# Two-layer gated SSM and expert-FFN block: first FFN's down products four steps behind, twelve places for spread expert weights

**Profile.** How to read it: one execution, slowest core, us unless ns; L and a number is a source line. 1 busy time by engine, 2 the same in 40 slices (tenths; PEclk the granted TensorE clock), 3 DMA queues, 4 the chain that set the end, 5 groups by cost and what they waited for, 6 DMA issues and landing times.

```text
span 150.5 us, 2256 instructions; the slowest of 8 cores (146.3 to 150.5 us)
## 1 busy us (share of the span) xinstructions
PE 129.8 (86%) x623; PEld 94.8 (63%) x623; DVE 121.5 (81%) x276; ACT 82.6 (55%) x179; POOL 92.4 (61%) x86
## 2 busy tenths in 40 slices
PE   6883677986797599976999999999999978999992
PEld 1451332442253398745878888888999535888892
DVE  0698999999998798996299999999965882868652
ACT  3278999999790122441345738475355322694440
POOL 4003497999982500004489999999996801099950
PEclk9999555699999999997799999999999999999999
DMA  4899999995302899623543437477283000000001
GB/s 126 181 307 365 340 329 337 342 359 160 120 25 81 255 357 320 246 38 85 159 108 98 108 75 88 90 114 135 30 101 114 4 0 2 0 0 4 0 0 35
DMA packets 11404, 21.21 MB, mean 141 GB/s; under 512 B 1760, under 2 KB 5632, under 8 KB 11392
## 3 DMA queue, kind: packets, MB, share of 16 engines
q1 hardware_dynamic: 11248, 20.94, 49.8%
q10 hardware_dynamic: 144, 0.13, 0.3%
HBM read 20.91 MB, written 0.16 MB: 140 GB/s over the span
## 4 chain that ended last, share of the span: by engine, by line
PE 47%; DVE 21%; DMA 11%; POOL 9%; issue 6%; ACT 2%; SPq 2%; DVEq 0%; POOLq 0%; ACTq 0%
PE ps_gu L1200 16%; PE ps_out L1241 7%; PE ps_gu L1215 7%; DVE state L1654 6%; PE ps_out L1257 4%; DMA ctx_t<-ctx_in 4%; DMA z_silu<-cw_far 3%; POOL state L668 3%; DVE state L1641 3%; POOL wide_hl L764 2%; DMA z_normed<-cw_far 2%; POOL hid L771 2%; DMA cw_far<-cw_t 2%; PE ps_b L1215 2%; PE ps_b L1084 2%
## 5 line engine op out<-in xcount | busy, mean ns | idle before, releaser
L1200 PE MATMUL ps_gu<-xn_next,wide_raw 128*128 128x256 f32 (+1 forms) x224 | 43.4, 343 | 0.5 <-ACT xn_next L857 0.5
L1200 PEld LDWEIGHTS ps_gu<-xn_next,wide_raw 128*128 128x128 f32 x224 | 36.9, 196 | 4.7 <-ACT xn_next L857 0.7
L1037 ACT ACTIVATE th<-ps_gu 128x256 f32<-128x256 f32 x29 | 11.2, 385 | 30.7 <-PE ps_gu L1200 26.0
L1241 PE MATMUL ps_out<-down_w,hid 128*128 128x256 f32 x88 | 22.6, 385 | 2.5 <-POOL hid L771 2.5
L764 POOL TENSOR_TENSOR wide_hl<-wide_raw,wide_hl 128x1024 fp32r<-128x1024 f32 x9 | 21.3, 2370 | 4.1 <-ACT wide_hl L857 2.3
L1666 DVE TENSOR_TENSOR_SCAN state<-ps_x,state 128x512 f32<-128x512 f32 x16 | 19.6, 1223 | 0.6
L1241 PEld LDWEIGHTS ps_out<-down_w,hid 128*128 128x128 f32 x88 | 15.7, 190 | 4.8 <-issue 3.1
L668 POOL TENSOR_TENSOR state<-state,c_now 128x1024 f32<-128x1024 f32 (+1 forms) x9 | 17.8, 1991 | 1.4 <-DVE state L1654 1.4
L1707 DVE SCALAR_TENSOR_TENSOR th<-th,ps_gu 128x256 f32<-128x256 f32 x29 | 11.9, 412 | 7.4 <-ACT th L1037 6.9
L771 POOL TENSOR_TENSOR hid<-hid,z_normed 128x256 f32<-128x256 f32 x9 | 6.5, 725 | 17.7 <-DVE hid L1616 16.4
L1654 DVE TENSOR_TENSOR_SCAN state<-ps_decay,state 128x1024 f32<-128x1024 f32 x7 | 16.0, 2280 | 0.0
(11 more groups left out here) (203 smaller groups left out, 233.5 us busy)
## 6 DMA issues: line engine op xcount, KB each, us to landing
wide_raw<-wide_in SPq DMA_DIRECT2D x20, 512.0 KB, 11.6
down_w<-down_in SPq DMA_DIRECT2D x20, 256.0 KB, 10.6
z_normed<-cw_far SPq DMA_DIRECT2D x5, 128.0 KB, 4.8
pack<-pack_in SPq DMA_DIRECT2D x2, 273.0 KB, 6.4
c_more<-c_far SPq DMA_DIRECT2D x1, 512.0 KB, 3.9
c_now<-c_far SPq DMA_DIRECT2D x1, 512.0 KB, 6.2
z_silu<-cw_far SPq DMA_DIRECT2D x6, 64.0 KB, 4.9
conv_w<-conv_in SPq DMA_DIRECT2D x2, 133.0 KB, 3.6
```

What stands on the lines that cost most here:

```text
L1200: mm = pe.matmul(gu_bank(arg)[:, out_cols], wide_raw[:, j, 1, first:first + P], xn_next[:, d, tokens], start=(d == 0), stop=(d == NH - 1))
L1241: mm = pe.matmul(ps_out[tile][:, 0:D], hid[:, arg % HID_PLACES, at:at + P], down_w[:, j, blk * D:(blk + 1) * D], start=(j == blk == 0), st ...
```

**Starting point.**

| what | value |
|---|---|
| time, median of 3 runs | 152.85 us (152.72 to 153.23) |
| profiled execution, its own time | 152.37 us |
| its span (first to last instruction), slowest core, core 5 | 150.5 us |
| spans of cores 0 to 7 | 146.3, 148.6, 148.9, 146.8, 148.0, 150.5, 146.3, 149.1 us |
| mean granted TensorE clock, cores 0 to 7 | 0.953, 0.954, 0.954, 0.952, 0.954, 0.943, 0.953, 0.951 |
| busy, core 5 | PE 129.8 us (86%), DVE 121.5 (81%), POOL 92.4 (61%), ACT 82.6 (55%) |
| first FFN's down products (L1241), core 5 | 88 matmuls, 60.9 to 117.5 us, 22.6 us busy, 2.5 us idle before them |
| chain that ended last | PE 47%, DVE 21%, DMA 11%, POOL 9%, issue 6% |

**Reference program.**

```python
# x (4,256,256), ctx_1024 (4,256,128); per layer a gated SSM block and a gated expert FFN
x = x + tanh(g_xattn[0]) * L0_xattn(ctx_1024, layernorm(x))     # 16-state scan, D_INNER 256
x = x + tanh(g_ffn[0])   * L0_ffn(layernorm(x))
x = x + tanh(g_xattn[1]) * L1_xattn(ctx_1024, layernorm(x))
x = x + tanh(g_ffn[1])   * L1_ffn(layernorm(x))

def L0_ffn(xf):                              # E=14 experts of 176 hidden units, shared 352, top 2
    logits = xf @ cls_w.T * silu(xf @ gate_w.T)
    scores = softmax(abs(logits))
    idx    = top_k(scores + extra_bias, 2)
    combine[t, idx] += 1 + scores * extra_scale            # (tokens, 14), zero elsewhere
    g = silu(einsum('td,efd->etf', xf, wg)); u = einsum('td,efd->etf', xf, wu)
    y = einsum('etd,te->td', einsum('etf,edf->etd', g * u, wd), combine)
    return y + silu(xf @ sg.T) * (xf @ su.T) @ sd.T
# L1_ffn: 16 experts of 128 hidden units, shared 256, weights normalised over the top 2
```

**Patch.** The down product of step m of the first FFN is ordered behind the gate and up products of step m+4 in place of m+3, for m from 2 to 16; those of steps 0 and 1 stay where they were, no down product follows step 5, and 17, 18 and 19 follow the last step's gate and up products. The hidden tiles get five places in place of four. The spread router weights get twelve places in place of four, the new ones in first-layer tiles that are no longer read, so the spread of step i waits for the weighing of step i-12. The loads of the second FFN's down weights are issued at other points of the sync queue's list.

```diff
@@ -85,7 +85,7 @@
 
 LAST_UNIT = NQ - 1
 
-HIDDEN_LAG, TURN_LAG, DOWN_LAG = (0, 1), 3, (3, 4)
+HIDDEN_LAG, TURN_LAG, DOWN_LAG = (0, 1), 3, (4, 4)
 HIDDEN_AT = {0: (0,), 1: (), 2: (), 3: (1,), 4: (2,), 5: (3, 4)}
 
 GATE_UNIT = 1
@@ -95,9 +95,9 @@
 LATE_AT = {0: "dt", 2: "dt_exp", 4: "z_norm"}
 
 TURNED_AT = {}
-DOWN_AT = ({21: (18, 19), 22: (20, 21)}, {11: (7, 8)})
+DOWN_AT = ({3: (0,), 4: (1,), 5: (), 21: (17, 18, 19), 22: (20, 21)}, {11: (7, 8)})
 HIDS = 3
-HID_PLACES = 4
+HID_PLACES = 5
 EARLY_PLACES = 6
 
 
@@ -120,7 +120,9 @@
 WEIGH_AT = {4: 2, 5: 3, 6: 4, 19: 19, 20: 20, 21: 21}
 WEIGH_AT.update({k: k - 1 for k in range(7, 19)})
 
-CW_PLACES = 4
+CW_PLACES = 12
+
+DOWN_NEXT_AT, LAST_DOWNS = {14: (0,), 15: (1,), 17: (2,), 19: (3,), 21: (4,)}, 5
 
 SCAN_STEP = 3
 DOWN_PLACES = 6
@@ -579,7 +581,9 @@
         cw_bank = ps_t[:, 0:L]
 
 
-        cw_now, cw3 = (z_normed[:, 0], z_normed[:, 1], z_silu[:, 0], z_silu[:, 1]), z_pick
+        cw_now = [place[:, t] for place in (z_normed, z_silu) for t in range(NH)]
+        cw_now += [place[:, 0, t] for place in (u, du, delta, skip) for t in range(NH)]
+        cw3 = z_pick
 
         def cw_parts(i):
 
@@ -728,15 +732,16 @@
             sp.dma_start(cw_far, cw_t[:]).then_inc(cw_stored, 16)
             sp.wait_ge(cw_stored, 16)
             for i in range(UNWEIGHED[-1] + 1, FIRST[1]):
-                if i % 2 and i >= 7:
-                    down_next((i - 7) // 2)
+                for j in DOWN_NEXT_AT.get(i, ()):
+                    down_next(j)
                 before = i - CW_PLACES
                 if before in BY_POOL:
                     sp.wait_ge(hid_by_pool, BY_POOL.index(before) + 1)
                 for rows, cols, e, tokens in cw_parts(i):
                     weights = cw_far[e:e + 1, tokens].broadcast_to([rows.stop - rows.start, tokens.stop - tokens.start])
                     sp.dma_start(cw_now[cw_place(i)][rows, cols], weights).then_inc(cw_s[cw_place(i)], 16)
-            down_next(NP[1] - 1)
+            for j in range(LAST_DOWNS, NP[1]):
+                down_next(j)
 
             sp.wait_ge(x_added, NH + 1)
             sp.dma_start(out, x_own[:]).then_inc(stored, 16)
```

**After the run.** Change in run time: -2.2%.

| | before | after |
|---|---|---|
| median | 152.83 us (151.09 to 154.89, 10 runs) | 149.17 us (148.60 to 149.89, 10 runs) |
| ratio, 95% interval | | 0.9779 [0.974, 0.9817] |
| profiled execution, its time and slowest span | 152.37, 150.5 us (core 5) | 148.85, 147.1 us (core 3) |
| spans, cores 0 to 7 | 146.3 to 150.5 us | 146.8, 146.0, 145.9, 147.1, 146.1, 146.7, 146.9, 146.8 us |

The account below looks back on a forecast made before the run. TensorE and VectorE were taken to share the bound, with one wait ahead separating the cores. Core 5 gains about 4.1 us, cores 0 and 6 stay near 146.3, so the slowest core loses about 3.8: 149.0 us, range 147.8 to 151.0.

Parts of the forecast that it names:

- The first wait sets the slowest core's span: First FFN, step 2's down product: core 5 waits 2.48 us for its weighing, core 0 hardly; core 0's span 4.2 us shorter.
- Step 6's gate and up products fill the wait, and VectorE's next step comes 4.1 us earlier: Ahead of step 2's down product: 1.73 us of products fill the wait, about 0.7 us stays; VectorE continues at 70.1 us.
- The low clock is part of the loss: Core 5 behind the wait: products take 3.30 us instead of 1.89 at clock 0.59; the remaining wait is too short for that.
- GpSimd moves less than PE, but the slack holds: GpSimd, full from 76 us, moves some 2.3 us earlier; the closest down product's slack goes from 0.56 to 1.3 us.
- The twelve places take away 2.2 us of waits on ScalarE: Near 110 to 115 us: twelve places for spread weights remove spread waits of 2.2 us on ScalarE.
- Rival: many spreads at once delay the first ones by 1.5 us: Ten or more spreads issued at once land the first 1.5 us later, wait and low clock stay: 153.6 us; slower 0.05.
- The total: Whole kernel: slowest core at 146.3 to 147.0 us, about 3.8 us less, time 149.0 us; faster 0.91.

**Why the time was forecast well, and what the forecast left out.**

A few words used here: a spread is the transfer that lays the router's weights of one step over the partitions, the weighing is GpSimd's multiplication of the hidden tile by them, and for steps 19 to 21 ScalarE copies the spread weights to PSUM and VectorE weighs.

The main cause of the gain is that two waits on the router's spread weights, one at the start and one at the end of the first FFN, are taken away together. With the lag of four and the fifth hidden place but four weight places and the old load points, the kernel took 153.16 us (ratio 0.9997 [0.9936, 1.0057]); with the twelve places and the new load points but lag three, 152.62 us (0.993 [0.9889, 0.9971]); with both, 149.17 us (0.9779 [0.974, 0.9817]). The traces of all eight cores say where, in us:

| kernel | PE's waits for GpSimd's weighing, by core | ScalarE's waits for the spreads of steps 19 to 21, by core | ratio |
|---|---|---|---|
| before | 0.3 to 2.5 | 0 to 4.1 | 1 |
| lag alone | 0 to 1.0 | 1.6 to 9.8 | 0.9997 |
| places and load points alone | 0.3 to 3.1 | 0 | 0.993 |
| after | 0 to 0.2 | 0 | 0.9779 |

(In the profiled execution of the lag alone the granted clock was low on some cores from some point after 112 us, 0.57 on core 3 from 116 to 124 us; on core 0, at 1.00 there, the copies wait 7.8 us.)

Point by point:

- **The first wait sets the slowest core's span.** Right. The prediction read that core 5 waited 2.48 us for step 2's weighing while core 0 hardly waited, and that its span was 4.2 us longer. Over the cores of the kernel before, the time at which GpSimd starts the first weighing all but orders the spans: 65.58 us gives 146.3, 65.88 gives 146.3, 66.34 gives 146.8, 67.00 gives 148.0, 67.34 gives 149.1, 67.40 gives 148.6, 68.21 gives 148.9 and 68.35 gives 150.5 us. After the change a core that starts it at 68.35 us has a span of 146.8 and one that starts it at 65.86 has 145.9 us: the arrival of the weights differs as before, and the span hardly follows it.
- **Step 6's gate and up products fill the wait, and VectorE's next step comes 4.1 us earlier.** Right: 3.9 us on core 5 (74.19 to 70.32 us). The wait expected to remain, 0.7 us, was 0 to 0.2 us. On core 0, where the weighing began at 68.35 us as it had on core 5 before, it was 0.24 us, since PE itself came to this place about 0.5 us later than core 5 had (step 0's down product at 61.54 against 61.02 us); on core 5 the weighing began at 68.04.
- **The low clock is part of the loss.** Right for core 5, where it was 0.59 from 70 to 74 us and is 1.00 after. What it weighs in the median is not separated, as a core whose clock falls has also waited long, but the spans point to a real share. In 25 executions of the kernel before, the slowest core had a mean clock of 0.944 or less 19 times, though only 82 of the 200 cores did; after the change it was 2 times of 12 (30 of 96 cores). With the places and load points alone it was 9 of 10, and the slowest core was there on average 1.5 us over the slowest of those at 0.951 or more. Where the clock was low is known only for the profiled executions. With the wait filled by eight matmuls of 1.89 us in all the clock stayed at 1.00 from 66 to 74 us and the kernel took 154.0 us (1.0053 [1.0012, 1.0094]); as the fill takes more than the 1.41 us that the low clock cost the eight gate and up matmuls on core 5 (3.30 against 1.89), this shows that filling does not pay, and not what the clock costs. The Trainium skill says in "TensorE: Matmul & The Clock Gate", section "Part 1: The HAM clock gate", that the clock depends on TensorE staying active; by that page the fill keeps the clock, and this trace agrees, with 1.00 on all eight cores.
- **GpSimd moves less than PE, but the slack holds.** Right in direction: it moved 2.9 us (2.3 expected), and step 15's down product had 1.75 us of slack (1.3 expected; the prediction's own terms, 0.56 us and a step of 2.7 less the 1.8 by which PE moves more than GpSimd, add up to nearer 1.5).
- **The twelve places take away 2.2 us of waits on ScalarE, a remark without a term in the sum.** This is the step that failed. The sum gave the whole gain to the lag and nothing to the places. GpSimd's work sets when four places come free, and GpSimd moves less than PE: with the lag alone the spread of step 19 was issued at 103.73 us, right behind step 15's weighing (103.69), reached its copy at 110.5, and ScalarE waited 5.83 us for it. The first wait came back at the end. Not all of it is the late issue: this spread took 6.8 us to its copy, where core 5 of the kernel before took 4.6 us (105.75 to 110.33), and why is open. Reading the row of the kernel before, where core 5 issues the last spread at 109.70 us and ScalarE waits for it until 115.37, the question to ask was what that row becomes when PE comes 4 us earlier and GpSimd 2.9.
- **The load points were not in the sum either.** With twelve places and the old points the kernel took 150.63 us (0.9833 [0.9779, 0.9888]), and ScalarE waited 3.2 to 6.1 us by core (not at all in the kernel after): on core 7 the load in front of step 19's spread waits for a down product until 100.27 us, and the spread goes out at 100.69. By the Trainium skill, "DMA: Bandwidth & Descriptors", section "Anatomy of one DMA — SWDGE (gpsimd) path", DMA engines do not wait on semaphores, the issuing sequencer does; the trace agrees, as the spread's issue follows the load's by 0.39 us although its place was free.
- **Rival: many spreads at once delay the first ones by 1.5 us.** It did not come. The first weighing starts between 65.86 and 68.35 us over the cores after, and between 65.58 and 68.35 before.
- **The total.** 149.0 us forecast, 149.17 measured. That it came out is in part luck: both halves were in the change, and the same sum would have given 149.0 for the lag alone, which took 153.16.

Left open is how the gain divides between places and load points. The lag of four with the new load points but four places was not run. A run with seven places (the last three steps with their own) took 150.78 us (0.9829 [0.9771, 0.9888]), and ScalarE's waits were zero on three of its cores and over 6 us on three others. Two of these cores whose GpSimd was equally far differ by how long the sync queue took to issue the spreads of steps 17 and 18 (2.96 and 2.65 us against 0.77 and 1.35), and why is open too.

**What to carry to other kernels.**

When a wait is hidden by running one engine further ahead, look at every buffer on the path that is freed by an engine that does not move along: here the whole gain was lost again 35 us later, at transfers that are issued only when GpSimd frees their place. Look at the transfer's time too, since the same spread took 3.9 us on one core and 7.2 on another. Test the parts of a change one by one before crediting one of them, since two waits in a row give nothing until both are gone. On several cores, set the cores' spans beside the time of the one event that differs between them; here it pointed at the first wait, though not at the second.

**What the runs showed of the hardware.**

- The time from the issue of a spread to the copy that waited for it was 4.6 us on core 5 of the kernel before (105.75 to 110.33 us), 6.8 us with the lag alone (103.73 to 110.49), 7.9 us on core 1 with seven places (101.91 to 109.84), and 7.2 us in the run with twelve places and the old load points (105.99 to 113.17), where a 256 KB load is issued right ahead of it. It was shortest, 3.9 us, on core 7 with the lag alone (102.00 to 105.92). A spread issued 6.3 us ahead of its copy (98.32 to 104.59, core 3 with seven places) was not waited for.
- Issuing the same two spreads took the sync queue 0.77 and 1.35 us on core 3 and 2.96 and 2.65 us on core 1 of one execution, with seven places.
- Cores with the same program get their first spread weights up to 2.8 us apart (first weighing at 65.58 to 68.35 us before the change, 65.86 to 68.35 after; in the run with the wait filled 66.47 to 70.14).
